# A bilinear recommender tower rebuilt: plain fp32 matmuls in two row halves of the array, batch in four chunks of 512

### What does this kernel compute?

```python
# 32 embedding tables (1000 to 125000 rows of 64), batch 2048
e = stack([tbl_f[ids[:, f]] for f in range(32)], axis=1)      # (2048, 32, 64)
p, q = e[:, ROW], e[:, COL]                                   # the 496 pairs i < j
z = einsum('bne,hne,bnh->bn', p, kernel, q)                   # kernel (64, 496, 64)
h = concatenate([z, dense_ctx], axis=1)                       # (2048, 512)
h = maximum(h @ W_top1 + b_top1, 0)                           # 512 -> 512
h = maximum(h @ W_top2 + b_top2, 0)                           # 512 -> 256
y = h @ W_top3                                                # 256 -> 1
```

### What was edited?

The kernel matrix is loaded whole, in fp32, into `kern`, its upper and lower 64 partitions holding the weights of the two fields of a pair. An event is now two fp32 matmuls with 64 contracted rows each, one in the upper and one in the lower row half of the array, 512 columns, into the two banks of one tile. There are 120 such events per chunk and 8 smaller ones for the pairs inside a field pair: 512 in all. High and low parts, `leaf_q`, the duplicating transfers and the folds are gone; VectorE multiplies straight with `emb`, and ScalarE makes one copy per transposed pair. A selection takes 8 units of 512 columns, 31 per chunk. Weights of the perceptron stay resident. The program is unrolled over four chunks.

```diff
-NB = 256
+CHUNKS = [(0, 512), (512, 512), (1024, 512), (1536, 512)]
+XR, PR, SLOTS, RR = 3, 8, 20, 6
+BATCH = 8
+LAG = 3
 # TensorE, one event
-                        nc.tensor.matmul(dst, split_k[:, at:at + 128], emb[:, ev.pair % UR, f, 0, :],
-                                         start=True, stop=False)
-                        last = nc.tensor.matmul(dst, split_k[:, at:at + 128], emb[:, ev.pair % UR, f, 1, :],
-                                                start=False, stop=True)
+                if ev.kind == "block":
+                    p = emb[:, slot(c, ev.m), 0:n]
+                    nc.tensor.matmul(tile[:, 0, 0:n], kern[0:D, ev.col:ev.col + 2 * D], p[0:D],
+                                     start=True, stop=True)
+                    nc.tensor.matmul(tile[:, 1, 0:n], kern[D:2 * D, ev.col:ev.col + 2 * D], p[D:2 * D],
+                                     start=True, stop=True).then_inc(tile_done, 1)
+                else:
+                    nc.tensor.matmul(tile[D:2 * D, 0, 0:n], kern[0:D, ev.col:ev.col + D],
+                                     emb[0:D, slot(c, ev.m), 0:n], start=True, stop=True)
+                    nc.tensor.matmul(tile[0:D, 1, 0:n], kern[D:2 * D, ev.col:ev.col + D],
+                                     emb[D:2 * D, slot(c, ev.q), 0:n], start=True, stop=True).then_inc(tile_done, 1)
 # VectorE, one event
+                if ev.kind == "block":
+                    q = emb[:, slot(c, ev.q):slot(c, ev.q) + 1, 0:n]
+                    nc.vector.tensor_tensor(prod[:, s, :, 0:n], tile[:, :, 0:n], q.to_broadcast([128, 2, n]),
+                                            ALU.mult).then_inc(mult_done, 1)
 # TensorE, one selection
+                for i in range(BATCH):
+                    e, o = UNITS[BATCH * k + i]
+                    _, strip, row = z_place(BATCH * k + i)
+                    done = nc.tensor.matmul(
+                        zacc[32 * strip:32 * strip + 32, 0:n], sel[:, 32 - row:64 - row],
+                        prod[:, (NE * c + e) % PR, o, 0:n],
+                        start=first and i < 4, stop=final and i >= BATCH - 4)
 # GpSimd, one pair of fields: 8 gathers of 128 rows
+            def gather(c, m):
+                p = NP * c + m
+                if p >= RR:
+                    pool.wait_ge(prep_filled, p - RR + 1)
+                for f in range(2):
+                    for n, t in enumerate(tiles_of(c)):
+                        ...
 # the start of TensorE's program: the first four pairs are transposed before the first event
+            for m in PREP_BEFORE:
+                prepare(0, m)
+            for c in range(NCH):
+                chunk(c)
+            tail(LAST)
```

More of the change, by code:

```diff
@@ L66, in event_plan @@
[L66 to L92, removed]
@@ L95 @@
[L95 to L121, removed]
@@ L140 @@
[L140 to L153, removed]
@@ L156 @@
[L156 to L175, removed]
@@ L178, in count, with __init__, event_plan @@
[L178 to L185, removed]
+FC = 512
+CHUNKS = [(0, 512), (512, 512), (1024, 512), (1536, 512)]
+NCH = len(CHUNKS)
+LAST = NCH - 1
+XR, PR, SLOTS, RR = 3, 8, 20, 6
+class Event:
+    def __init__(self, kind, m, q, col):
+        self.kind, self.m, self.q, self.col = kind, m, q, col
+        self.width = 2 if kind == "block" else 1
+def event_plan():
+    events, col = [], 0
+    for q in range(1, NP):
+        for m in range(q):
+            events.append(Event("block", m, q, col))
+            col += 2 * D
+        if q % 2:
+            events.append(Event("inner", q - 1, q, col))
+            col += D
+    return events, col
@@ new lines @@
+EVENTS, KCOLS = event_plan()
+NE = len(EVENTS)
+ROW_START = {q: min(n for n, ev in enumerate(EVENTS) if ev.q == q) for q in range(1, NP)}
+K_END = {q: max(ev.col + ev.width * D for ev in EVENTS if ev.q == q) for q in range(1, NP)}
+CTX_UNITS = CTX // 2
+UNITS = [(n, o) for n, ev in enumerate(EVENTS) for o in range(ev.width)]
+BATCH = 8
+NBATCH = len(UNITS) // BATCH
+assert NBATCH * BATCH == len(UNITS) and len(UNITS) + CTX_UNITS == 64 * NZ
+BATCH_END = [UNITS[BATCH * k + BATCH - 1][0] for k in range(NBATCH)]
@@ new lines, with z_place @@
+BATCH_OF = {n: max(u // BATCH for u, (x, _) in enumerate(UNITS) if x == n) for n in range(NE)}
+LAG = 3
+def z_place(u):
+    at = u + CTX_UNITS
+    return at // 64, at % 4, 2 * (at % 64 // 4)
+Z_END = [max(u // BATCH for u in range(len(UNITS)) if z_place(u)[0] == z) for z in range(NZ)]
+SELECT_AT = {}
+for _k in range(NBATCH):
+    SELECT_AT.setdefault(BATCH_END[_k] + LAG, []).append(_k)
+PREP_HERE = {m: (ROW_START[m] - 8 if m > 4 else ROW_START[4] - 7) for m in range(4, NP)}
+PREP_BEFORE = {0: 108, 1: 112, 2: 116, 3: 121}
@@ L188, in dlrm_tower, with tiles_of, landed @@
+MLP_AT = [9, 12, 15, 18, 21, 24, 27]
+SLOT_FREE = {m: (next(n for n, ev in enumerate(EVENTS) if ev.kind == "block" and (ev.m, ev.q) == (m, NP - 1))
+                 if m < NP - 2 else NE - 1) for m in range(NP)}
+def tiles_of(c):
+    first, n = CHUNKS[c]
+    return range(first // 128, (first + n) // 128)
+def landed(c, m):
+    p = NP * c + m
+    return sum(16 * 2 * len(tiles_of(x // NP)) for x in range(p % RR, p + 1, RR))
 def dlrm_tower(nc, dense_t, ids, tables, w1, b1, w2, b2, w3, kmat, ident_in, sel_in, out):
-    ids_v = ids.rearrange("(c t p) f -> c p t f", t=BT, p=128)
@@ L199, in sem @@
             return ctx.enter_context(nc.semaphore(name))
[L201 to L213, removed]
+        kern = sb("kern", [128, KCOLS])
+        emb = sb("emb", [128, SLOTS, FC])
+        rows = sb("rows", [128, RR, FC // 128, 2, D])
+        prod = sb("prod", [128, PR, 2, FC])
+        zs = sb("zs", [128, NZ, FC])
+        h1 = sb("h1", [128, M1, FC])
+        h2 = sb("h2", [128, M2, FC])
+        y_row = sb("y_row", [1, FC])
+        w1_sb = sb("w1_sb", [128, NZ, N1])
+        w2_sb = sb("w2_sb", [128, M1, N2])
+        sel = sb("sel", [128, 64])
         ident = sb("ident", [128, 128])
-        ids_sb = sb("ids_sb", [128, BT, F], U32)
+        ids_sb = sb("ids_sb", [128, B // 128, F], U32)
         b1_sb = sb("b1_sb", [128, M1])
@@ L256, in dlrm_tower, with slot @@
         block = ctx.enter_context(nc.Block())
-        def staging(p):
-            return spare[:, (p % SR) * KPIECE:(p % SR + 1) * KPIECE]
+        def slot(c, m):
+            return (NP * c + m) % SLOTS
         def tail_bank(step):
[L263 to L270, removed]
+            return [tiles[0][:, 0, :], tiles[0][:, 1, :], tiles[1][:, 0, :], tiles[1][:, 1, :],
+                    tiles[2][:, 0, :], tiles[2][:, 1, :], misc[:, :]][step]
@@ L272, in _ @@
         @block.gpsimd
         def _(pool):
[L274 to L287, removed]
+            def gather(c, m):
+                p = NP * c + m
+                if p >= RR:
+                    pool.wait_ge(prep_filled, p - RR + 1)
+                for f in range(2):
+                    for n, t in enumerate(tiles_of(c)):
+                        field = 2 * m + f
@@ L299, in chunk @@
-            def chunk(c, first, last):
-                for g in range(2, NG):
-                    gather(c, g)
-                if first:
-                    for g in range(NG - ER, NG):
-                        pool.wait_ge(gathered[g % ER], 2 * GF * BT * 16)
-                    for p in POOL_PIECES:
-                        k_low_part(p)
-                    pool.wait_ge(k_low_pool, len(POOL_PIECES))
-                if not last:
-                    for g in range(NG - ER, NG):
-                        pool.wait_ge(gathered[g % ER], count(c, 2 * GF * BT * 16, 2 * GF * BT * 16))
-                    load_ids(c + 1)
-                    gather(c + 1, 0)
-                    gather(c + 1, 1)
@@ L318, in _ @@
-            load_ids(0)
-            gather(0, 0)
-            gather(0, 1)
-            chunk(0, True, False)
-            with pool.Fori(1, NCH - 1) as c:
-                chunk(c, False, False)
-            chunk(NCH - 1, False, True)
+                        ).then_inc(gathered[p % RR], 16)
+            pool.wait_ge(ids_in[0], 16)
+            for m in range(NP):
+                gather(0, m)
+            pool.wait_ge(ids_in[1], 16)
+            for c in range(1, NCH):
+                for m in range(NP):
+                    gather(c, m)
@@ L352, in spread_leaves @@
-            def spread_leaves(c, m):
-                g = m // 2
-                if positive(c - 1, NE, LAST_LEAF[g] + 1):
-                    sp.wait_ge(mult_done, count(c - 1, NE, LAST_LEAF[g] + 1))
-                    sp.sem_inc(leaves_free, 1)
-                sp.wait_ge(prep_kept, count(c, NP, m + 1))
-                strips = D * (m % 2)
-                for half in range(2):
-                    sp.dma_start(leaf_q[strips:strips + D, g, half * NB:(half + 1) * NB],
-                                 plain[half::2, m % YR, :]).then_inc(leaf_in[m % YR], 16)
@@ L420, in _, with load_dense @@
-            for p in range(SR):
-                stage(p)
+            def load_dense(c):
```

(280 more changed lines are left out.)

315 lines of the change are left out of this document (74 added, 241 removed).

### What does the profiler show before the change?

One profiled execution on the slowest core, in us unless ns is written; L12 is line 12 of the kernel. 1 busy time (PEld: TensorE's weight loads), 2 busy tenths in 40 slices (PEclk: granted clock), 3 DMA queues, 4 the chain that ended last, 5 costly groups with the idle time before them and its releaser, 6 DMA issues.

```text
span 1050.4 us, 23185 instructions
## 1 busy us (share of the span) xinstructions
PE 984.8 (94%) x8550; PEld 755.4 (72%) x8550; DVE 854.4 (81%) x842; ACT 152.7 (15%) x376; POOL 538.6 (51%) x529
## 2 busy tenths in 40 slices
PE   0498999999999999999999999999999999999999
PEld 0366667777767777787767777777777877777776
DVE  1378799789987899778988899888997889888993
ACT  1222332111011101120101110111011200111101
POOL 5774577765465644556365534656535553660000
PEclk9989999999999999999999999999999999999999
DMA  4587677644355433554256433554335542563320
GB/s 130 146 223 212 174 212 188 178 111 100 85 140 161 111 81 93 145 144 105 61 138 162 120 92 84 145 161 107 84 93 146 140 109 61 125 187 91 84 79 1
DMA packets 90537, 131.54 MB, mean 125 GB/s; under 512 B 22472, under 2 KB 39248, under 8 KB 90448
## 3 DMA queue, kind: packets, MB, share of 16 engines
q1 hardware_dynamic: 73808, 113.12, 39.2%
q0 software_dynamic: 16640, 17.07, 8.0%
HBM read 46.21 MB, written 0.01 MB: 44 GB/s over the span
## 4 chain that ended last, share of the span: by engine, by line
PE 82%; DMA 5%; SPq 5%; issue 3%; POOL 3%; DVE 2%; ACT 1%; DVEq 0%; POOLq 0%
PE tile L597 26%; PE zacc L632 22%; PE tile L599 22%; PE misc L662 5%; PE misc L645 3%; PE misc L666 3%; POOL rows L288 2%; DMA spare<-in_kmat 2%; DMA emb<-parts 2%; SPq L350 1%; DVE prod L542 1%; SPq L349 1%; SPq L361 1%; DVE split_k L521 1%; PE misc L670 1%
## 5 line engine op out<-in xcount | busy, mean ns | idle before, releaser
L542 DVE TENSOR_TENSOR prod<-tile,leaf_q 128x1024 f32<-128x1024 f32 (+1 forms) x576 | 652.7, 1160 | 121.8 <-PE tile L599 116.9
L288 POOL DMA_INDIRECT rows<-in_tbl,ids_sb x512 | 520.3, 1016 | 365.7 <-PE misc L645 201.6
L597 PE MATMUL tile<-emb,split_k 128*128 128x256 f32 x2176 | 583.3, 303 | 23.9 <-issue 9.4
L599 PE MATMUL tile<-emb,split_k 128*128 128x256 f32 x2176 | 540.3, 284 | 0.0
L597 PEld LDWEIGHTS tile<-emb,split_k 128*128 128x128 f32 x2176 | 416.1, 191 | 120.2 <-issue 73.4
L599 PEld LDWEIGHTS tile<-emb,split_k 128*128 128x128 f32 x2176 | 418.1, 192 | 1.1
L632 PE MATMUL zacc<-prod,sel 128*32 128x256 f32 x3526 | 297.2, 388 | 0.1
L632 PEld LDWEIGHTS zacc<-prod,sel 128*32 128x32 f32 x3526 | 109.2, 109 | 88.6 <-issue 3.1
L551 DVE TENSOR_TENSOR prod<-prod 128x1024 f32<-128x1024 f32 x112 | 137.4, 1227 | 3.8
L458 ACT CAST parts<-misc 128x256 fp32r<-128x256 f32 x128 | 47.8, 374 | 415.5 <-PE misc L645 406.3
L527 DVE TENSOR_TENSOR parts<-plain,parts 128x256 fp32r<-128x256 f32 x128 | 55.9, 437 | 44.2 <-ACT plain L459 44.0
(11 more groups left out here) (22 smaller groups left out, 63.3 us busy)
## 6 DMA issues: line engine op xcount, KB each, us to landing
emb<-parts SPq DMA_DIRECT2D x512, 128.0 KB
leaf_q<-plain SPq DMA_DIRECT2D x256, 64.0 KB
spare<-in_kmat SPq DMA_DIRECT2D x31, 512.0 KB, 4.5
spare<-in_w SPq DMA_DIRECT2D x42, 256.0 KB
rows<-in_tbl,ids_sb POOLq DMA_INDIRECT x512
zs<-in_dense_t SPq DMA_DIRECT2D x64, 2.0 KB
rows<-in_w SPq DMA_DIRECT2D x4, 256.0 KB, 3.7
parts<-in_w SPq DMA_DIRECT2D x2, 256.0 KB, 4.9
```

Of the source, the lines that this page charges most:

```text
L288: pool.indirect_dma_start(rows[:, g % ER, t, f, :], None, tables[field], bass.IndirectOffsetOnAxis(ap=ids_sb[:, t, field:field + 1], axis= ...
L542: nc.vector.tensor_tensor(prod[:, e % PR, 0:n].rearrange("p o h b -> p o (h b)"), tiles[e % XR][:, 0:n * FC].rearrange("p (o x) -> p o x", ...
L597: nc.tensor.matmul(dst, split_k[:, at:at + 128], emb[:, ev.pair % UR, f, 0, :], start=True, stop=False)
L599: last = nc.tensor.matmul(dst, split_k[:, at:at + 128], emb[:, ev.pair % UR, f, 1, :], start=False, stop=True)
```

### How long did it take before?

| what | value |
|---|---|
| measured, median of 3 | 1049.59 us |
| span of the profiled execution | 1050.4 us, granted TensorE clock 0.992 |
| TensorE matmul busy | 984.8 us (94%) |
| VectorE busy | 854.4 us (81%) |
| GpSimd busy | 538.6 us (51%) |
| ScalarE busy | 152.7 us (15%) |
| DMA | 131.54 MB, mean 125 GB/s |

### What was predicted before the run?

TensorE was taken to bound the kernel: events 471, selections 248, perceptron 95 and transposes 45 sum to 859 us; the start, about 10 us of gather delays and 5 us of tail bring 925 us, 8 times in 10 between 880 and 1010.

### What happened to the run time?

Change in run time: -13.0%.

The changed kernel takes 913.31 us (median of 4 runs, 913.06 to 914.0) against 1049.19 us in the same comparison: ratio 0.8696, 95% interval 0.8671 to 0.872. That is 136 us less, where 124 had been forecast.

A forecast was written before the change was run, and what follows sets the result against it.

The forecast's parts named there:

- One event costs one half's time: TensorE's event matmuls: if the two row halves run side by side, an event costs one time, 0.92 us per 512 columns.
- The forecast for no overlap, 1390 us: TensorE's events: if matmuls of the two row halves do not overlap, events cost 942 us, not 471; kernel about 1390 us.
- Events, 471 us forecast: TensorE's event matmuls: 512 events at 0.92 us each, 471 us, if the row halves run side by side.
- Selections, 248 us forecast: TensorE's selections: 124 of them at 2.0 us for 512 columns, four column strips overlapping, 248 us.
- Perceptron 95 and transposes 45 us forecast: TensorE: perceptron 83 us for seven chunks, so 95 for eight; 256 transposes, 53.2 us busy, of which 45 counted.
- Start and tail, 65 us forecast: Outside TensorE's work: 32 gathers before the first event, about 7 + 40 + 3 us; later gathers about 10, tail about 5.
- VectorE at 600 us, off the bound: VectorE's products: 480 at 1160 ns, 557 us, and 64 half-height ones, some 40 us: about 600 us, no longer near the bound.

### Why was the prediction right?

The main cause of the 136 us is that TensorE needs 213.0 us for 512 rows of the batch in place of 246.2 (four periods: 133 us). The largest part read from the timelines is the stream of the events itself, 129 us before and 110 after; the wide chunk is what keeps this gain from being lost again. With the rebuilt kernel put back to 256 rows per chunk the event matmuls streamed no slower (0.21 to 0.22 us for half the columns, against 0.43), yet the period was 241.0 us and the time 1001.88 us: of the 33 us per 512 rows only 5 were left, and the other 28 went mostly into twice as many borders between kinds of matmul and into waits for VectorE.

The forecast was 925 us (880 to 1010), a sum of TensorE's work and the start. Its terms:

- **One event costs one half's time.** It had been assumed, and named as the main risk, that the matmuls of the two row halves run side by side. They do: an event shows as two pairs of records, one of each half; both records of a pair start together and the next pair 0.43 us later. With both in the same row half the kernel took 1324.5 us, so the overlap is worth 411 us. The forecast for no overlap, 1390 us, had the right mechanism; it was too high because it took 0.92 us per event and counted the 32 small events, which overlapped by column halves anyway. The Trainium skill, "TensorEngine Tiling (Array Packing)", Theoretical Speedup, gives up to 2x for a contracted size of 64; here it is the full 2x, 0.86 us per pair of records in one half and 0.43 in two.
- **Events, 471 us forecast.** Two records of 0.427 us make 0.855 us, not 0.92; with borders, which the forecast put at nothing, the events take 4 x 121.8 = 487 us. The term was nearly right by luck: two errors cancel in part.
- **Selections, 248 us forecast.** By their starts they take 4 x 57.5 = 230 us, 1.85 us for each of 124 and not 2.0. This 18 us makes up for the 16 that the events had too little, which is luck as well.
- **Perceptron 95 and transposes 45 us forecast.** Four periods have 94 and 40.
- **Start and tail, 65 us forecast.** Beyond four periods the span has 60.2 us. The first event came at 45.64 us, not 50, since the first gather starts at 3.19 us; after that TensorE waited 4.92 and 3.76 us for gathers, about the 10 us forecast. That the events between these waits run at half rate had not been forecast.
- **VectorE at 600 us, off the bound.** It was 602.2. But its relief did not bring the gain: with the folds of the kernel before taken out, VectorE fell from 81% to 69% and the time stayed (ratio 1.0002).

What the prediction lacked is the comparison with what it replaced. It summed the new kernel and did not ask why the old sum was larger. Three things can be read from the starts of TensorE's records, in us per 512 rows of the 33:

- **The stream of the events, about 19.** The 1088 fp32r matmuls before start 0.12 us apart, some 129 us, against 256 pairs of records 0.43 us apart, 110 us. A part of the 129 is padding (136 groups of 4 fields, 544 places for 496 pairs).
- **The loop, about 4.** The kernel before leaves TensorE idle for some 2.1 us at each turn of its loop over chunks, two turns per 512 rows; the unrolled kernel does not.
- **Borders, about 6.** Before, only the 72 selections cost something, some 0.29 us each (0.09 before, 0.10 inside and 0.11 behind), 21 us; transposes and perceptron were visited for nothing. After, TensorE leaves the events 50 times, 31 of them for selections, and every visit costs about 0.29 us, 15 us. That is also why transposes and perceptron take 7 us more.

About 4 us are not traced to a cause. No run isolates the stream or the loop; they are sums of readings. The price of a border was measured by itself: with selections of half the size, 124 more of them and nothing else changed, the kernel took 946.06 us, 0.26 us for each. The Trainium skill, "TensorEngine Tiling (Array Packing)", Key Properties, says that changing the tiling mode drains TensorE; the 0.10 us on either side agree with that, and so do the free visits of the kernel before, whose events, transposes and perceptron all use the whole 128x128 array.

That the wide chunk also keeps VectorE ahead is part of the gain: with 256 rows a product took 684 ns, more than half of 1217, and about 7 of the 28 us were waits for it. This share is read from distances in the timeline and was not isolated by a run. How much the old fp32r scheme would have gained from 512 rows, or from being unrolled, was not tried; so the 28 us are what the width is worth to the rebuilt kernel, not a share of the gain that holds whatever comes first.

### What carries over to other kernels?

When TensorE is 94% busy in modelled time, look at distances between starts, in the kernel that is to be replaced too: inside a kind of matmul they give its stream, and where the kind changes they give the price of the change. In this kernel each added visit to a selection cost about a quarter of a microsecond, and a gain in the stream of the matmuls came through only with fewer, longer groups. Two matmuls with 64 contracted rows cost one here when they lay in different row halves; check it in the timeline, where they must start together. Before relieving an engine that is second in busy time, take some of its work out and see whether the time moves.

### What had not been expected

- In the kernel after, the first events run at half rate: L312 records start 0.85 us apart up to 68.28 us and 0.42 to 0.43 us apart from 73.3 us on. TensorE waits for gathers twice in between (4.92 and 3.76 us). The timeline:

```profile
54.54 1.09 PE L345 MATMUL misc<-ident,rows 128*128 128x128 f32 x4 [4.92 <-DMA rows<-in_tbl,ids_sb]
...
57.43 1.05 PE L312 MATMUL tile<-emb,kern 64*128 64x512 f32 x1
...
58.28 1.05 PE L312 MATMUL tile<-emb,kern 64*128 64x512 f32 x1
...
64.54 1.09 PE L345 MATMUL misc<-ident,rows 128*128 128x128 f32 x4 [3.76 <-DMA rows<-in_tbl,ids_sb]
...
73.31 0.59 PE L312 MATMUL tile<-emb,kern 64*128 64x512 f32 x1
73.74 0.59 PE L312 MATMUL tile<-emb,kern 64*128 64x512 f32 x1
```

  The granted clock fits. The trace has it at 0.50, the lower of its two levels (1.2 GHz), from 53.55 to 60.37 and from 63.79 to 70.61 us, and at 1.00 (2.4 GHz) between these and behind them; it fell each time while TensorE waited for a gather and rose after several events in a row. So a wait for gathers cost more than its own length: the events behind it ran at half rate. The first events (from 45.64 us, 0.85 us apart or more) lie before the first entry of the clock, which is at 50.13 us; for them only the spacing tells. The stretches (us, busy time of each engine, then PEclk, DMA share, GB/s):

```profile
64.00:71.00 7.00, 6.46 (x20) 2.27 (x24) 2.45 (x2) 0.59 (x1) 5.17 (x7) 0.53 0.11 23
71.00:75.00 4.00, 4.00 (x26) 1.41 (x28) 2.33 (x3) 0.00 (x0) 3.08 (x4) 1.00 0.15 29
```

- Plain fp32 in two row halves streams no slower than the split into two fp32r passes did: per pair of fields and 512 rows 0.855 / 4 = 0.214 us (an event of 0.855 us holds four pairs), against 2 x 4 x 0.12 / 4 = 0.24 us before (eight matmuls for four pairs).
- A product of VectorE of half the width costs 684 ns against 1217: 56%, not half.
